# A decoder block on eight cores: the list that sets the order of all units is laid anew

## What was changed

The tuple `ORDER` is replaced by another order of the same units; no function and no constant besides it differs. Shown are the openings and the ends of both lists; between them most units have moved by a few places.

```diff
 ORDER = (
-    (0, ('wload', 1)), (0, ('load',)), (0, ('zero',)), (0, ('ln', 1)), (0, ('wsplit', 1)), (0, ('nrm', 1)),
-    (0, ('wload', 0)), (1, ('load',)), (0, ('wload', 11)), (0, ('wsplit', 0)), (1, ('ln', 1)), (0, ('xT', 1)),
-    (0, ('wload', 5)), (0, ('wload', 2)), (0, ('onehot',)), (0, ('wload', 3)), (0, ('wload', 10)), (0, ('qk', 0)),
-    (0, ('wload', 4)), (0, ('wsplit', 3)), (0, ('qk', 1)), (0, ('later',)), (0, ('wsplit', 10)), (0, ('split', 0)),
-    (0, ('wsplit', 2)), (0, ('count', 'd')), (0, ('wload', 6)), (1, ('nrm', 1)), (0, ('count', 'u')),
-    (0, ('wload', 16)), (0, ('wload', 8)), (0, ('wsplit', 11)), (0, ('qk', 2)), (0, ('split', 1)), (0, ('qk', 3)),
-    (0, ('wload', 7)), (0, ('wload', 9)), (0, ('wsplit', 4)), (0, ('wsplit', 5)), (0, ('wsplit', 6)), (0, ('v', 0)),
+    (0, ('wload', 1)), (0, ('load',)), (0, ('zero',)), (0, ('wsplit', 1)), (0, ('ln', 1)), (0, ('nrm', 1)),
+    (0, ('wload', 0)), (0, ('wload', 11)), (0, ('wsplit', 0)), (0, ('wload', 10)), (0, ('wload', 2)), (1, ('load',)),
+    (0, ('xT', 1)), (0, ('wsplit', 11)), (0, ('onehot',)), (0, ('wsplit', 10)), (0, ('wload', 3)), (0, ('wload', 8)),
+    (0, ('qk', 0)), (0, ('wload', 16)), (0, ('wsplit', 3)), (0, ('wload', 9)), (0, ('wsplit', 2)), (0, ('wload', 4)),
+    (0, ('wload', 6)), (0, ('wload', 5)), (0, ('wload', 7)), (0, ('split', 0)), (1, ('ln', 1)), (0, ('qk', 1)),
+    (0, ('count', 'd')), (0, ('v', 0)), (0, ('count', 'u')), (0, ('split', 1)), (0, ('qk', 2)), (0, ('wsplit', 5)),
+    (0, ('qk', 3)), (0, ('wsplit', 4)), (0, ('wsplit', 8)), (0, ('later',)), (0, ('mask rows', 0)),
...
-    (1, ('OT', 'c', 1, 0)), (1, ('h', 0)), (1, ('Y', 'c', 1, 0)), (1, ('ln', 3, 1)), (0, ('D', 1)), (1, ('hk', 0)),
-    (1, ('nrm', 3, 1)), (1, ('tq', 0)), (1, ('y', 1)), (1, ('tT', 0)), (1, ('qT', 1)), (1, ('G', 1)), (1, ('U', 1)),
-    (1, ('h', 1)), (1, ('hk', 1)), (1, ('D', 0)), (1, ('tq', 1)), (1, ('tT', 1)), (1, ('D', 1)),
+    (0, ('tT', 1)), (1, ('G', 0)), (1, ('OT', 'c', 1, 0)), (1, ('U', 0)), (1, ('h', 0)), (1, ('Y', 'c', 1, 0)),
+    (0, ('D', 1)), (1, ('ln', 3, 1)), (1, ('hk', 0)), (1, ('nrm', 3, 1)), (1, ('tq', 0)), (1, ('y', 1)),
+    (1, ('tT', 0)), (1, ('qT', 1)), (1, ('G', 1)), (1, ('U', 1)), (1, ('h', 1)), (1, ('hk', 1)), (1, ('tq', 1)),
+    (1, ('D', 0)), (1, ('tT', 1)), (1, ('D', 1)),
 )
```

More of the change, by code:

```diff
@@ L68 @@
-    (0, ('wload', 16)), (0, ('wload', 8)), (0, ('wsplit', 11)), (0, ('qk', 2)), (0, ('split', 1)), (0, ('qk', 3)),
-    (0, ('wload', 7)), (0, ('wload', 9)), (0, ('wsplit', 4)), (0, ('wsplit', 5)), (0, ('wsplit', 6)), (0, ('v', 0)),
-    (0, ('split', 2)), (0, ('qk', 4)), (0, ('split', 3)), (0, ('kload',)), (0, ('wsplit', 7)), (0, ('qk', 5)),
-    (0, ('wsplit', 9)), (0, ('split', 4)), (0, ('qk', 6)), (0, ('v', 1)), (0, ('split', 5)), (0, ('wsplit', 8)),
-    (0, ('qk', 7)), (0, ('wsplit', 16)), (0, ('mask rows', 0)), (0, ('qload', 0)), (0, ('split', 6)),
@@ L73 @@
[L73 to L76, removed]
[7 rows of a table removed]
-    (0, ('wsplit', 12)), (1, ('qk', 6)), (0, ('wload', 18)), (0, ('wload', 21)), (1, ('split', 5)),
[3 rows of a table removed]
@@ L88 @@
-    (0, ('wload', 20)), (1, ('split', 6)), (0, ('wsplit', 17)), (0, ('wsplit', 19)), (0, ('V', 'a', 1, 1)),
-    (0, ('wsplit', 18)), (1, ('split', 7)), (0, ('mask rows', 3)), (0, ('S', 'a', 1, 2)), (0, ('turn rows', 2)),
[3 rows of a table removed]
-    (1, ('split', 9)), (0, ('turn rows', 3)), (0, ('mask rows', 4)), (1, ('M', 'a', 1, 0)), (0, ('wsplit', 21)),
-    (0, ('ln', 2, 0)), (0, ('xv', 0)), (0, ('OT', 'a', 1, 2)), (1, ('M', 'a', 1, 1)), (0, ('OT', 'a', 1, 3)),
-    (1, ('qload', 3)), (0, ('xzero',)), (0, ('scale rows', 4)), (1, ('M', 'a', 0, 0)), (0, ('round rows', 4)),
[30 rows of a table removed]
+    (0, ('wload', 1)), (0, ('load',)), (0, ('zero',)), (0, ('wsplit', 1)), (0, ('ln', 1)), (0, ('nrm', 1)),
@@ new lines @@
+    (0, ('qk', 3)), (0, ('wsplit', 4)), (0, ('wsplit', 8)), (0, ('later',)), (0, ('mask rows', 0)),
+    (0, ('wsplit', 6)), (0, ('split', 2)), (0, ('v', 1)), (0, ('split', 3)), (0, ('qk', 4)), (0, ('kload',)),
+    (0, ('wsplit', 9)), (0, ('wsplit', 7)), (0, ('qk', 5)), (0, ('scale rows', 0)), (1, ('nrm', 1)),
+    (0, ('split', 4)), (0, ('split', 5)), (0, ('qk', 6)), (0, ('qload', 0)), (0, ('qk', 7)), (0, ('split', 6)),
+    (0, ('split', 7)), (0, ('qk', 8)), (0, ('qk', 9)), (1, ('xT', 1)), (0, ('round rows', 0)), (0, ('qload', 1)),
@@ new lines @@
+    (0, ('split', 8)), (0, ('qload', 2)), (0, ('M', 'a', 1, 0)), (0, ('split', 9)), (0, ('wload', 12)),
[4 rows of a table added]
+    (0, ('wload', 15)), (0, ('mT', 'a', 0, 0)), (1, ('split', 2)), (0, ('round rows', 1)), (0, ('wsplit', 13)),
[3 rows of a table added]
+    (0, ('wsplit', 15)), (0, ('wload', 21)), (0, ('mask rows', 2)), (0, ('wsplit', 14)), (0, ('S', 'a', 0, 2)),
+    (1, ('qk', 6)), (1, ('split', 5)), (0, ('S', 'a', 0, 3)), (0, ('turn rows', 1)), (0, ('scale rows', 2)),
[4 rows of a table added]
+    (0, ('wsplit', 19)), (0, ('mask rows', 3)), (0, ('V', 'a', 1, 1)), (0, ('turn rows', 2)), (1, ('qk', 8)),
@@ L126 @@
+    (0, ('wsplit', 22)), (0, ('S', 'a', 1, 3)), (1, ('qload', 1)), (1, ('qk', 9)), (1, ('kload',)),
+    (0, ('scale rows', 3)), (0, ('round rows', 3)), (0, ('Y', 'a', 0, 0)), (1, ('qload', 2)), (0, ('OT', 'a', 1, 0)),
[34 rows of a table added]
 )
```

## What the kernel has to compute

```python
x = x + attn(layernorm(x))        # 32 query heads, 8 key heads, head 64, RoPE, causal, a sink per head
x = x + xattn(layernorm(x), ctx)  # 16 heads of 16; keys and values from a 64-wide context; causal,
                                  # so only its first 100 rows count
x = x + ffn(layernorm(x))         # 256 -> 704 -> 256, silu(g) * u, fp8 with scales per row, reordered columns

def qlinear(qx, sx, s, W, idx):   # each of the three FFN products
    Wr = W[:, idx]
    ws = max(abs(Wr), axis=1) / 448
    return qx * sx @ (fp8(Wr / ws) * ws).T * s
# x: (32, 100, 256) float32, reordering indices are inputs
```

## The kernel as it stood

| | |
|---|---|
| time, median of 3 runs | 250.52 us (249.52 to 253.0) |
| time of the profiled execution | 250.07 us, its span 248.3 us |
| spans of the eight cores | 245.0 to 248.3 us |
| TensorE busy | 180.3 us (73%) |
| VectorE busy | 191.5 us (77%) |
| ScalarE busy | 107.1 us (43%) |
| GpSimd busy | 118.8 us (48%) |
| chain that ended last, by engine | VectorE 43%, TensorE 26%, issue 13%, ScalarE 5%, GpSimd 5%, DMA 3% |

### Profiler output for the unedited kernel

The page is one execution under the profiler, slowest core; times in us unless marked ns, Lnnn a source line. Parts: engine busy times, 40 slices in busy tenths (PEclk is TensorE's granted clock), DMA queues, the critical chain, the costliest instruction groups (busy, mean ns, idle before and its releaser), DMA issues.

```text
span 248.3 us, 4749 instructions; the slowest of 8 cores (245.0 to 248.3 us)
## 1 busy us (share of the span) xinstructions
PE 180.3 (73%) x1692; PEld 152.9 (62%) x1692; DVE 191.5 (77%) x437; ACT 107.1 (43%) x239; POOL 118.8 (48%) x124
## 2 busy tenths in 40 slices
PE   0065745647366999899998999999999896860703
PEld 0052624636346889698876889898979775740401
DVE  0396897798989698989998788643899798879581
ACT  2214564435246497847813574252331435322211
POOL 3146567793987987879470154332130335203000
PEclk9999599799889999999999999999999999975555
DMA  4985555545763147773301112000100000000000
GB/s 98 266 267 198 165 162 147 150 128 123 152 187 112 50 128 207 217 179 96 92 19 26 21 44 61 6 0 3 33 3 2 4 0 6 17 0 17 0 17 19
DMA packets 24417, 21.22 MB, mean 85 GB/s; under 512 B 16370, under 2 KB 20314, under 8 KB 24394
## 3 DMA queue, kind: packets, MB, share of 16 engines
q1 hardware_dynamic: 23850, 19.47, 29.0%
q0 software_dynamic: 544, 1.44, 2.7%
HBM read 15.88 MB, written 4.51 MB: 82 GB/s over the span
## 4 chain that ended last, share of the span: by engine, by line
DVE 43%; PE 26%; issue 13%; ACT 5%; POOL 5%; DMA 3%; SPq 3%; DVEq 0%; ACTq 0%; POOLq 0%
PE slot L591 7%; PE slot L520 3%; DVE rope L1219 3%; DVE rope L1218 2%; PE slot L744 2%; DVE attn_out L1272 2%; PE slot L572 2%; PE slot L564 2%; DVE attn_outT_lo L1106 2%; DVE wo_lo L1128 2%; DVE row_max_a L1234 2%; POOL rope_sums L1009 2%; DVE row_max_c L1234 2%; DMA XK<-in_woT 2%; SPq L500 2%
## 5 line engine op out<-in xcount | busy, mean ns | idle before, releaser
L520 PE MATMUL slot<-xT_hi,wqk_hi 128*128 128x200 f16 x80 | 22.5, 282 | 19.8 <-DVE wqk_lo L1128 7.9
L979 POOL TENSOR_TENSOR ffn_rows<-ffn_rows 128x512 f32<-128x512 f32 (+2 forms) x8 | 11.6, 1448 | 35.2 <-DVE ffn_rows L1088 35.2
L1009 POOL TENSOR_TENSOR rope_sums<-rope 128x200 f32<-128x200 f32 x20 | 21.5, 1076 | 13.9 <-DVE rope L1219 13.2
L591 PE MATMUL slot<-V,probs 100*100 100x68 f32 x256 | 25.0, 251 | 0.0
L591 PEld LDWEIGHTS slot<-V,probs 100*100 100x100 f32 x256 | 24.1, 168 | 0.9 <-issue 0.3
L520 PEld LDWEIGHTS slot<-xT_hi,wqk_hi 128*128 128x128 f16 x80 | 8.7, 109 | 22.7 <-issue 12.5
L520 PE MATMUL slot<-xT_lo,wqk_hi 128*128 128x200 f16 x80 | 22.5, 282 | 0.0
L520 PE MATMUL slot<-xT_hi,wqk_lo 128*128 128x200 f16 x80 | 22.5, 281 | 0.0
L996 POOL TENSOR_TENSOR rstd<-var_eps,half 100x1 f32<-100x1 f32 (+1 forms) x10 | 6.3, 634 | 27.1 <-DVE var_eps L1167 27.1
L885 ACT ACTIVATE probs<-slot 100x800 f32<-100x800 f32 x16 | 13.3, 834 | 11.5 <-PE slot L568 11.5
L872 ACT ACTIVATE split<-rope_sums 128x400 f16<-128x400 f32 x20 | 10.7, 532 | 17.0 <-POOL rope_sums L1010 13.6
(11 more groups left out here) (206 smaller groups left out, 588.3 us busy)
## 6 DMA issues: line engine op xcount, KB each, us to landing
rotated_qk<-split SPq DMA_DIRECT2D x20, 200.0 KB
QA<-rotated_qk SPq DMA_DIRECT2D x32, 100.0 KB, 3.0
XK<-in_woT SPq DMA_DIRECT2D x8, 256.0 KB, 3.1
QA<-in_wqkT SPq DMA_DIRECT2D x6, 256.0 KB, 7.0
maskT_m<-in_maskT SPq DMA_DIRECT2D x2, 625.0 KB
XK<-in_wqkT SPq DMA_DIRECT2D x4, 256.0 KB, 4.6
KA<-rotated_qk SPq DMA_DIRECT2D x8, 100.0 KB
ffn_rows<-in_w_down SPq DMA_DIRECT2D x2, 352.0 KB, 3.2
```

Source lines behind the costliest of these rows:

```text
L520: ins = pe.matmul(out, a(x), b(y), start=(first and i == 0), stop=(last and i == len(pairs) - 1))
L591: ins = pe.matmul(tile(at, *t)[0:T, n // 4, (n % 4) * W:(n % 4) * W + W], PR[kind][:, p, n * T:(n + 1) * T], v, start=True, stop=True)
L979: pool.tensor_tensor(w, w, wf[2][0:rows, 0:m * cols], ALU.subtract).then_inc(row_sub, 1)
L1009: pool.tensor_tensor(rsum[:, k, 0, :], abcos[:, k, 0, :], ab[:, k, 1, :], ALU.subtract)
```

## Measured

The kernel now needs 2.9% more time.

The kernel with the new list took 258.04 us (median of 10 runs, 256.57 to 265.27) against 250.82 us before. The ratio is 1.0289, with a 95% interval of 1.0254 to 1.0323: 7.2 us slower, outside the range that was given. Ratios leave out executions that were clearly slower than the rest, for the most part because the cores of one die ran at a lower clock, so a time worked out from a ratio (times 250.7 us) can differ from a median.

What follows compares the result with a forecast made beforehand. VectorE and its hand-overs were taken to set the pace before 75 us, TensorE in the middle. Some 3 us won back less about 1 us given back left about 2 us: 248.5 us, between 244.8 and 252.8 us.

Steps and rivals of the forecast that it cites:

- In the middle an order can win next to nothing: From 150 to 175 us TensorE is the limit, 24.86 of 25 us busy; an order wins next to nothing there.
- the sum: Whole kernel: some 3 us won back, about 1 us given back, leaving a gain of about 2 us.
- About 3 us are won back from VectorE's idle time and from GpSimd's overlap: Before 75 us: about a third of 6.5 us VectorE idle and of 2.4 us early RoPE surplus, some 3 us.
- The surplus: Two RoPE groups on VectorE take 741 and 744 ns against 577 while GpSimd makes its sums: 4.8 us over both.
- The ends of the lists are nearly alike, well under 1 us: Last sequence's FFN: still one chain; quantising its last hidden rows before the second-last output moves well under 1 us.
- The strongest way to the other side, weights that queue behind a blocked load: Early stage: weights 9, 4, 6, 5, 7 queue behind weight 16's load; with 4.2 us split waits, near 254 us.

## Looking back

### Why the prediction was wrong

**The main cause.** The new order loses most where TensorE is the limit. With only the order after the first scores taken from the new list the kernel is 5.9 us slower (ratio 1.0237), with only the part after the second group's first scores 1.4 us (1.0056), and so some 4.5 of the 7.2 us come from between the two, about 78 to 135 us. There VectorE's evictions, which free TensorE's slots, stand behind row scalings and RoPE products that lie under GpSimd's RoPE work, and TensorE runs dry behind them. In the new list it stands 1.5 us at 115 to 119 us on all eight cores and 0.5 to 1.3 us at 85 to 88 us on seven; from 81 to 126 us the old list has no wait over 0.55 us. From 120 to 126 us the granted clock then is 0.54 to 0.89 on six cores, where it was full before, and from 114 to 126 us TensorE of the slowest core gets 7.2 us of work done, counted at full clock, instead of 11.3. The clearest case of the lengthening stands in the kernel that takes only the order after the first scores from the new list: a scaling of 128x2 took 2.17 us there instead of 0.15, through three instructions of GpSimd in a row, and TensorE then stood 1.26, 0.55 and 0.67 us. In the whole new list that scaling is short (0.15 us), so this case is no part of its own 7.2 us. With GpSimd's RoPE sums, low halves and row products cut to 8 columns, the order after the first scores cost 2.7 us instead of 5.9, and in the whole new list with this cut TensorE was full at full clock from 84 to 108 us. So the place of the loss is shown, and that over half of what this part of the order costs in the joined kernel hangs on GpSimd's work; what each wait costs in the new list itself is not shown.

The Trainium skill's page "SBUF — State Buffer", section "Who interferes with whom", says that a VectorE instruction with two SBUF inputs, against a GpSimd instruction that reads SBUF, and a tensor_scalar in a two-port mode can be blocked for the whole of GpSimd's instruction when that one is issued first. The trace agrees, and shows a scaling that waited through three in a row (2.17 us); no run shows which mode this scaling ran in. The same section of the Trainium skill says that a tensor_reduce never contends on trn2. The trace agrees: the reductions over the FFN rows, which read SBUF, took 674 ns before and 677 after.

**"In the middle an order can win next to nothing."** This step failed, and with it the sum, which put nothing for a loss there. It was read from 24.86 of 25 us busy between 150 and 175 us, and taken for the whole middle; an order that can't win there can still lose. The slack in front of TensorE was small between 78 and 135 us, where VectorE is nearly as full (21 to 23 of 25 us in the kernel before).

**"About 3 us are won back from VectorE's idle time and from GpSimd's overlap."** Wrong in sign. VectorE's busy time rose from 191.5 to 200.3 us with the same instructions; the first product of RoPE went from 577 to 719 ns, and no RoPE group got shorter. The surplus itself was there, and larger than the 4.8 us that the prediction read from two groups: with GpSimd's work cut the old list's VectorE is busy for 180.7 us. But that units laid anew would meet GpSimd less was assumed, and no row said so. Of VectorE's idle time 1.06 us went from 20 to 30 us, none that can be told from 40 to 50 us (a median of 7.5 us busy in both), and the opening as a whole costs 2.0 us (the new opening with the old rest, 1.0079) instead of winning 2: the row maxima that the first scores wait for come behind two more RoPE units and a row scaling, the first scores start at 80.7 us instead of 79.0 (medians), and on core 4 TensorE waits 4.5 us for the maxima instead of 1.7.

**"The ends of the lists are nearly alike, well under 1 us."** A little off: all that comes after the first scores of the second group costs 1.4 us. Where in it was not taken further.

**The strongest way to the other side, weights that queue behind a blocked load.** The outcome was on that side, but not that way: ScalarE's wait for weights is 8.1 us in all, 8.2 before, and it lies in the first 15 us in both, ahead of the weights that were meant; for those ScalarE stands 0.3 us at most. The new list does issue the masks' loads at 30 us instead of 10 us, and a write behind them took 10.1 us, but ScalarE stood only 0 to 2.3 us for it. With these loads put back early the kernel took 1.0326 of the old time, no better: ScalarE then stood 0.7 to 6.1 us for a weight that came late behind them.

**What stays open.** The parts add up to 7.9 us for 7.2. With GpSimd cut the two full lists are 6.4 us apart, of which the order after the first scores makes 2.7 and the opening so 3.7; the first scores come 3.7 us later there, too (76.2 for 72.5 us, medians). The cut helps the old opening more than the new one, and why was not tried. So what hangs on GpSimd is the larger part of the loss after the first scores (3.3 of 5.9 us, its latency included), not the cause of the whole; the other 2.7 us were placed no closer than that 1.4 us of the loss lie behind the second group's first scores.

### What to carry to other kernels

Where an engine is full, a new order has nothing to win and the whole slack to lose: look at what feeds it, and ask whether the feeding engine has room, before calling the stretch safe. Join the two orders at a point where the units done are the same, and run both halves: two runs here said where 7 us went, which a reading of the longest wait had put in the wrong place. A long wait on the chain is worth what the waits beside it leave: behind the same late loads ScalarE stood 8.0 to 13.1 us in one order, which cost 9.4 us, and 0 to 2.3 us in the other. And moving one load moves others: the run that put these loads early made a weight late, so it did not measure the write alone.

### What the runs showed of the hardware

- A VectorE instruction that meets GpSimd need not get in between two of its instructions: 0.15 us became 2.17 us, through 0.62, 0.61 and 0.94 us of GpSimd's work in a row. In the kernel before two scalings at the same place, under the same three, took 0.44 and 0.15 us.
- Two writes of 200 KB, issued some 3 us after 1.7 MB of loads on the same queue, took 10.1 us to land, where the median of these writes in the same run is 2.2 us. With the loads put early the wait for them was gone, and with the loads put there in the old list such a write took 9.9 to 12.3 us: the loads just ahead of them, not the writes' own size, set their time.
- Short gaps of TensorE can cost twice. With the old opening and the new rest, after waits of 1.26, 0.55 and 0.67 us, core 4 was granted the lower of the clock's two levels (1.2 for 2.4 GHz) from 101 to 103 us; the mean is 0.86 over 12 us, which is 0.14 x (4.78 + 6.00) = 1.5 us beside the waits. In the new list a wait of 1.5 us was followed by the lower level from 119 to 125 us on core 1, and by none on two of the eight cores: the same wait need not have the same price.
